# Update phase of a graph layer: rolled shifts, a new order of steps, and the last four tiles side by side

## The edit

Five things change.

1. Shifts. `head_b` is loaded by four DMAs from one and the same source, one to each 32 partitions, and `head_a` by a single DMA that shifts by one row for each 32 partitions (before: four DMAs with four shifts, and four equal ones). A pair takes 11 DMAs in place of 17, and moves the same bytes. The shift of a line is thereby reversed within each block, so the sums of the node phase are put in the same order: they get one more ScalarE copy and one more VectorE copy (`roll`) for each pair of heads before their transposes.
2. At the beginning the sync engine waits for the weights and signals them before it issues the loads of the first two pairs, and not after them; the bias `b3` gets a signal of its own, and the first mean of the messages is made ahead of the other constants.
3. In a turn, the first layer is cut in two halves with the transposes of `o` between them, and the second layer comes before the transposes of `z` on TensorE. On VectorE the finishing tile's residual and statistics (which wait for the projection) and the routing's counts come ahead of the first head product; the last steps of y also.
4. The loop ends after 25 turns. The last four tiles are finished next to each other, each in a PSUM bank of its own.
5. Buffers: `xr`, `z`, `row` and `both` have four copies, `oT` and `zT` two.

```diff
                     for k in range(2):
                         b = 2 * (g % 2) + k
-                        at = (2 * j + k) * TW
-                        for q in range(4):
-                            sp.dma_start(head_a[b][q * HD:(q + 1) * HD, 0:width], qT_d[at:at + HD, n0:n0 + width]).then_inc(head_in[b], 16)
-                            sp.dma_start(head_b[b][q * HD:(q + 1) * HD, :, 0:width],
-                                         bass.AP(tensor=qT_d.tensor, offset=qT_d.offset + (at + q) * N + n0, ap=[[N, HD], [4 * N, FB], [1, width]])).then_inc(head_in[b], 16)
+                        at = (2 * j + k) * TW * N + n0
+                        for line in range(LINES):
+                            sp.dma_start(head_b[b][line * HD:(line + 1) * HD, :, 0:width],
+                                         bass.AP(tensor=qT_d.tensor, offset=qT_d.offset + at + (LINES - 1) * N, ap=[[N, HD], [LINES * N, FB], [1, width]])).then_inc(head_in[b], 16)
+                        sp.dma_start(head_a[b][:, 0:width],
+                                     bass.AP(tensor=qT_d.tensor, offset=qT_d.offset + at, ap=[[N, LINES], [N, HD], [1, width]])).then_inc(head_in[b], 16)
...
+                sp.wait_ge(w["in"], 16 * w["loads"])
+                sp.sem_inc(s["w_loaded"], 1)
                 load_xT(0)
                 load_pair(0)
+                load_xT(1)
                 load_pair(1)
-                load_xT(1)
                 load(0)
                 load(1)
-                sp.wait_ge(w["in"], 16 * w["loads"])
-                sp.sem_inc(s["w_loaded"], 1)
...
# TensorE, one turn
-                for t in TURNS:
+                for t in range(NT):
                     f, e = finishing(t), routing(t)
+                    first_layer(t, 0)
                     if f is not None:
                         turn_o(f)
-                    if t < NT:
-                        first_layer(t)
+                    first_layer(t, 1)
                     if f is not None:
                         project(f)
                     if e is not None:
                         count(e)
...
                     if t + 1 < NT:
                         aggregate(t + 1)
+                    second_layer(t)
                     if f is not None:
                         turn_z(f)
-                    if t < NT:
-                        second_layer(t)
-                        turn_y(pairs_of(t)[-1])
+                    turn_y(pairs_of(t)[-1])
                     if f is not None:
                         gate(f)
...
# VectorE, one turn (as it stands after the change)
+                    if t:
+                        first = start_y(t - 1)
+                        divide(pairs_of(t - 1)[-1])
+                        centre_y(t - 1, first)
+                    if e is not None:
+                        route(e)
...
+                    if f is not None:
+                        start_z(f)
+                    if e is not None:
+                        fill(e)
+                    if t:
+                        end_y(t - 1, first)
+                    if made:
+                        head(made[-1], 0)
+                    if f is not None:
+                        centre_z(f)
+                    if made:
+                        head(made[-1], 1)
+                    if e is not None:
+                        place(e)
+                    if t + 1 < NT:
+                        mean(t + 1)
+                    if f is not None:
+                        end_z(f)
...
# ScalarE, one turn (as it stands after the change)
+                    if t:
+                        root1(t - 1)
+                    relu(t, 0)
+                    if f is not None:
+                        copy_oT(f)
+                    if t:
+                        scale_y(t - 1)
+                    relu(t, 1)
...
# TensorE, after the turns
+                for f in range(CLOSE, NT):
+                    turn_o(f)
+                for f in range(CLOSE, NT):
+                    project(f)
+                count(CLOSE - 1)
+                turn_z(CLOSE)
+                turn_z(CLOSE + 1)
+                gate(CLOSE)
...
# node phase, last steps: ScalarE, VectorE
+                    nc.scalar.activation(pair[j % 2][:, :, HD:ROLL], pair[j % 2][:, :, 0:ROLL - HD], ACT.Copy).then_inc(pair_ready, 1)
...
+                for j in range(H // 2):
+                    dve.wait_ge(pair_ready, j + 1)
+                    if j >= 2:
+                        dve.wait_ge(pair_turned, j - 1)
+                    nc.vector.tensor_copy(roll[j % 2][:, :].rearrange("e (b u i) -> e b u i", b=FB, u=LINES), rolled(pair[j % 2])).then_inc(roll_ready, 1)
...
+def rolled(pair):
+    whole = pair[:, :, :]
+    return bass.AP(tensor=whole.tensor, offset=whole.offset + (LINES - 1) * ROLL, ap=[list(whole.ap[0]), [LINES * ROLL, FB], [1 - ROLL, LINES], [1, HD]])
```

More of the change, by code:

```diff
@@ L39 @@
 FB = NF // P
+LINES = P // HD
+ROLL = HD + LINES - 1
 VW = HD + 1
@@ L282, in node_phase @@
         sharp = l.sb("sharp", [P, 2 * H])
-        pair = [l.sb(f"pair{j}", [P, NF]) for j in range(2)]
+        pair = [l.sb(f"pair{j}", [P, NF // HD, ROLL]) for j in range(2)]
+        roll = [l.sb(f"roll{j}", [P, NF]) for j in range(2)]
         by_row = l.sb("by_row", [P, 2, TW])
@@ L982, in update_phase @@
         o = l.sb("o", [P, 2 * FIN, D])
-        oT = l.sb("oT", [P, 2, P])
+        oT = [l.sb(f"oT{p}", [P, 2, P]) for p in range(2)]
         cnt = l.sb("cnt", [P, P])
@@ L988, in update_phase @@
         y = l.sb("y", [P, FIN, D])
[L989 to L995, removed]
+        xr = [l.sb(f"xr{b}", [P, D]) for b in range(FIN)]
+        z = [l.sb(f"z{b}", [P, D]) for b in range(FIN)]
+        zT = [l.sb(f"zT{p}", [P, 2, P]) for p in range(2)]
+        stats1, mv1, rstd1, shift1 = l.sb("stats1", [P, 6]), l.sb("mv1", [P, 2]), l.sb("rstd1", [P, 1]), l.sb("shift1", [P, 1])
+        stats2 = [l.sb(f"stats2{p}", [P, 6]) for p in range(2)]
+        mv2 = [l.sb(f"mv2{p}", [P, 2]) for p in range(2)]
+        rstd2 = [l.sb(f"rstd2{p}", [P, 1]) for p in range(2)]
+        shift2 = [l.sb(f"shift2{p}", [P, 1]) for p in range(2)]
         logits = l.sb("logits", [P, NE])
@@ L1004, in update_phase @@
         row_f = l.sb("row_f", [P, 2])
-        row = [l.sb(f"row{p}", [P, 2], I32) for p in range(2)]
+        row = [l.sb(f"row{b}", [P, 2], I32) for b in range(FIN)]
         ps_a = [l.ps(f"ps_a{p}", [P, WIDE]) for p in range(2)]
         ps_y = l.ps("ps_y", [P, FIN, 2, TW])
-        ps_h = [l.ps(f"ps_h{j}", [P, 4, P]) for j in range(2)]
+        ps_h = [l.ps(f"ps_h{j}", [P, 512]) for j in range(2)]
         ps_o = l.ps("ps_o", [P, 512])
@@ L1024, in update_phase @@
         tail_in = [l.sem(f"tail_in{p}") for p in range(2)]
-        stored = [l.sem(f"stored{p}") for p in range(2)]
-        placed = [l.sem(f"placed{p}") for p in range(2)]
+        stored = [l.sem(f"stored{b}") for b in range(FIN)]
+        placed = [l.sem(f"placed{b}") for b in range(FIN)]
         def rows_of(t):
@@ L1087, in _, with first_layer @@
                     if f is not None:
[L1088 to L1094, removed]
+                        store(f)
+                for f in range(CLOSE, NT):
+                    store(f)
+                for b in range(FIN):
+                    sp.wait_ge(stored[b], 32 * ((NT + FIN - 1 - b) // FIN))
             @block.tensor
             def _(pe):
-                def first_layer(t):
+                def first_layer(t, half):
                     p, r = t % 2, rows_of(t)
[L1100 to L1104, removed]
+                    if half == 0:
+                        pe.wait_ge(xT_in[p], 16 * (t // 2 + 1))
+                        pe.wait_ge(s["agg_ready"], t + 1)
+                    if t:
+                        pe.wait_ge(s["hT_ready"], 2 * (t - 1) + half + 1)
+                    for j in range(4 * half, 4 * half + 4):
                         for k in range(3):
-                            last = nc.tensor.matmul(ps_h[j // 4][:, j % 4, 0:r], w3[:, k, j * P:(j + 1) * P],
+                            last = nc.tensor.matmul(ps_h[half][:, j % 4 * P:j % 4 * P + r], w3[:, k, j * P:(j + 1) * P],
                                                     xT[p][:, k, 0:r] if k < 2 else aggT[p][:, 0:r], start=(k == 0), stop=(k == 2))
-                        if j % 4 == 3:
-                            last.then_inc(s["mlp1_done"], 1)
+                    last.then_inc(s["mlp1_done"], 1)
                 def second_layer(t):
@@ L1125, in aggregate @@
                         pe.wait_ge(s["agg_ready"], t)
-                    if routing(t - 1) is not None:
-                        pe.wait_ge(s["filled"], 2 * routing(t - 1) + 2)
+                        if routing(t - 1) is not None:
+                            pe.wait_ge(s["filled"], 2 * routing(t - 1) + 2)
                     for k in range(FB):
@@ L1192, in gate @@
                     for k in range(2):
```

(137 more changed lines are left out.)

248 lines of the change are left out of this document (128 added, 120 removed).

## The computation

```python
# graph part of a node
agg = segment_sum(relu([xn[src], edge_attr] @ W1 + b1) @ W2 + b2, dst) / count
h   = relu([xn, agg, u] @ W3 + b3) @ W4 + b4
gnn = layernorm(h + xn) * gamma + beta
# attention part, per head; qn has 32 components
kv_mod = einsum('ni,nj,ne->ije', kn, kn, vN)          # second order
kv     = einsum('nd,ne->de', kn, vN)
y = A * einsum('ni,nj,ije->ne', qn, qn, kv_mod) + scale**2 * B * (qn @ kv) + scale**4 * C * vsum
mix = (y[1:] / y[0]) @ Wproj.T + bproj
x = x + gnn + mix
# experts
z = layernorm(x); top2 of z @ gate_w + gate_b; x = layernorm(x + weighted experts(z))
```

## Where the time went without the edit

| | us |
|---|---|
| median of 3 runs | 1774.64 (1773.58 to 1776.55) |
| the profiled execution's own time | 1769.89 |
| its span in the profile | 1768.1 |
| TensorE busy (matmul) | 1532.1 (87%) |
| VectorE busy | 1079.3 (61%) |
| ScalarE busy | 552.4 (31%) |
| edge phase's last addition, and the first DMA of the update phase | 854.94, 856.27 |
| last instructions of the update phase's GpSimd, and the next phase's first | 1383.40, 1393.63 |

### Its profile

One profiled execution on the slowest core, in us unless ns is written; L12 is line 12 of the kernel. 1 busy time (PEld: TensorE's weight loads), 2 busy tenths in 40 slices (PEclk: granted clock), 3 DMA queues, 4 the chain that ended last, 5 costly groups with the idle time before them and its releaser, 6 DMA issues. The chain is left out here.

```text
span 1768.1 us, 26592 instructions
## 1 busy us (share of the span) xinstructions
PE 1532.1 (87%) x7494; PEld 894.2 (51%) x7495; DVE 1079.3 (61%) x2166; ACT 552.4 (31%) x1167; POOL 586.4 (33%) x643
## 2 busy tenths in 40 slices
PE   4999998679999999999349999999997179999786
PEld 2444443223333333333147767676674069999632
DVE  5888885346666666666325677777775534444266
ACT  1232322334444444444102222323232023332232
POOL 3000000677777777777000001010102412222175
PEclk9999998889999999999669999999997589999955
DMA  2222231888888888887259999888871378222154
GB/s 92 84 86 86 83 95 45 273 280 262 266 259 266 257 268 263 253 259 250 70 125 202 200 216 216 212 212 199 217 189 52 109 248 285 73 71 68 53 153 136
DMA packets 181014, 310.99 MB, mean 176 GB/s; under 512 B 30279, under 2 KB 107452, under 8 KB 180940
## 3 DMA queue, kind: packets, MB, share of 16 engines
q1 hardware_dynamic: 129084, 169.58, 35.6%
q0 software_dynamic: 42640, 132.14, 23.7%
q10 hardware_dynamic: 9216, 8.39, 1.5%
HBM read 264.31 MB, written 45.69 MB: 175 GB/s over the span
## 5 line engine op out<-in xcount | busy, mean ns | idle before, releaser
L747 POOL DMA_INDIRECT e_hid<-proj_kept,n_src x416 | 398.1, 957 | 408.6 <-issue 403.7
L762 PE MATMUL e_ps_h<-n_w1b,e_attr 128*128 128x512 f32 x832 | 391.8, 612 | 29.7 <-DMA e_attr<-in_attrT 20.3
L844 DVE TENSOR_TENSOR e_hid<-e_ps_h,e_hid 128x1024 f32<-128x1024 f32 x207 | 251.1, 1223 | 156.1 <-PE e_ps_h L762 126.2
L876 ACT ACTIVATE e_hid<-e_hid 128x1024 f32<-128x1024 f32 x207 | 218.7, 1057 | 297.2 <-DVE e_hid L844 295.4
L762 PEld LDWEIGHTS e_ps_h<-n_w1b,e_attr 128*128 128x128 f32 x832 | 150.3, 191 | 273.8 <-issue 187.4
L1467 POOL DMA_INDIRECT rows_kept<-u_z,u_row x50 | 50.7, 1013 | 474.7 <-ACT u_z L1272 464.7
L1304 DVE TENSOR_TENSOR u_head_b<-u_head_a,u_head_b 128x2048 f32<-128x2048 f32 (+2 forms) x56 | 112.7, 2018 | 72.3 <-DMA u_head_b<-qT_kept 72.1
L1733 ACT ACTIVATE m_hT<-m_ps_h,w_b 128x128 f32<-128x128 f32 x256 | 73.2, 369 | 197.8 <-PE m_ps_h L1694 197.8
L1106 PE MATMUL u_ps_h<-u_xT,v_w 128*128 128x128 f32 (+1 forms) x800 | 124.9, 280 | 10.9 <-issue 9.9
L1694 PEld LDWEIGHTS m_ps_h<-m_zT,m_w_tile 128*128 128x128 f32 x1024 | 125.9, 194 | 4.9 <-DVE m_zT L1761 1.7
L1694 PE MATMUL m_ps_h<-m_zT,m_w_tile 128*128 128x128 f32 x1024 | 126.5, 277 | 1.0 <-DVE m_zT L1761 1.0
(11 more groups left out here) (265 smaller groups left out, 1899.7 us busy)
## 6 DMA issues: line engine op xcount, KB each, us to landing
u_head_b<-qT_kept SPq DMA_DIRECT2D x160, 256.0 KB, 6.9
e_attr<-in_attrT SPq DMA_DIRECT2D x34, 768.0 KB, 6.3
w_w<-in_ew SPq DMA_DIRECT2D x32, 512.0 KB, 5.6
u_head_a<-qT_kept SPq DMA_DIRECT2D x160, 64.0 KB, 6.6
m_z<-rows_kept ACTq DMA_DIRECT2D x64, 128.0 KB, 2.0
outs_kept<-m_y POOLq DMA_DIRECT2D x64, 128.0 KB, 2.2
u_head_b<-qT_kept SPq DMA_DIRECT2D x32, 218.5 KB, 5.2
e_hid<-proj_kept,n_src POOLq DMA_INDIRECT x416, 4.0
```

Source lines behind the costliest of these rows:

```text
L747: nc.gpsimd.indirect_dma_start(out=hid[slot][0:r, lane, :], out_offset=None, in_=d["proj"][:, :], in_offset=bass.IndirectOffsetOnAxis(ap=c ...
L762: last = nc.tensor.matmul(ps_h[j][0:r, lane % 2, :], attr[p][:, at:at + r], w1b[:, :], start=True, stop=True)
L844: last = nc.vector.tensor_tensor(hid[slot][:, 2 * j:2 * j + 2, :], ps_h[j][:, :, :], hid[slot][:, 2 * j:2 * j + 2, :], ALU.add)
L876: last = nc.scalar.activation(hid[slot][:, 2 * j:2 * j + 2, :], hid[slot][:, 2 * j:2 * j + 2, :], ACT.Relu)
```

## A guess before measuring

It took the update phase as bound by the sync engine at its start, TensorE in the middle and a serial four-engine chain in the drain: 1774.6 - 26 - 9.5 + 8 + 2.5 = 1749.6 us; forecast 1749, range 1730 to 1764.

## On the chip

Slower: a run takes 2.8% more time than it did.

| | before, us | after, us |
|---|---|---|
| median | 1774.11 | 1824.11 (1819.14 to 1832.99, 4 runs) |
| ratio | | 1.0285, 95% interval 1.0242 to 1.0329 |
| span of the profiled execution | 1768.1 | 1824.2 |

The change makes the kernel 2.85% slower. Here is where the 56.1 us of the two spans lie. A turn is read from one matmul, the one on `tail` that opens the attention of the tile.

What follows compares the result with a forecast made beforehand.

Steps and rivals of the forecast that it cites:

- the one on the DMAs: Update phase's steady turns: the DMA, 0.90 busy, is not the limit there; shorter issue of the pairs gives a few us.
- The start: Start of the update phase: earlier weights signal and shorter issue bring the first full-width load from 909 to 882-884, gaining 26 us.
- the signal's 21 us: Start of the update phase: the signal for the weights comes about 21 us earlier, 877.75 to 856.3.
- The steady turns: Update phase's middle: VectorE waiting for the projection makes a 17.1 us loop against about 16.3 average; costs 8 us.
- The drain: End of the update phase: the last four tiles overlap, so VectorE's chain takes 27 us in place of 36.3, gaining 9.5.
- The node phase: End of the node phase: two copies more in its chain, costing 2.5 us.
- The rival named by the prediction: Update phase: full DMA queues take back the start's gain, VectorE's loop costs 1.5 us a turn; about 1782 us, slower 0.04.

## Afterwards

### Why the prediction was wrong

It forecast 1749 us, faster, by an early start, an overlapped drain and slightly longer turns. The kernel took 1824.11 us, where the kernel before took 1774.11. The step that failed is the one on the DMAs. The prediction set nothing against joining the loads into fewer DMAs, and only counted the issues saved, since the DMA, "0.90 busy, is not the limit there". The runs show that this joining costs 90 us.

**The main cause.** The small operand of a head product, `head_a` (256 KB), is loaded by a single DMA whose source pattern begins with a dimension of 4, and by the packets such a DMA is carried by four of the 16 DMA engines. No view shows the engines one by one. What shows it:
- With that load alone split into four DMAs of 32 rows, and all else of the change kept, the kernel took 1733.95 us, 90 us less. Put alone into the kernel before, a single DMA of this kind, its source repeated and not shifted, made it 1863.39 us, 88 us more. So neither the new order of the steps nor the shifted source is the cause.
- It is not that the DMA is large, or issued last, or has one dimension more. Issued ahead of the large loads it left the kernel at 1815.08 us. Two DMAs of half the size in its place, with a leading dimension of 2, made it 1896.22 us (one run each). Three row loads of 128 KB in the kernel before, given a leading dimension of 2, took it to 1907.55 us; given one of 16, 1778.44 us, which can't be told from the 1772.92 us of the kernel before (ratio 1.0022, 0.9999 to 1.0045).
- The packets fit that count of engines: with the single DMA 3361 fewer, 28 x (6 x 16 + 2 x 12) = 3360; with three DMAs a tile on two engines 1008 fewer, 24 x 3 x 14; with a leading dimension of 16 none.

A pair of heads is 2816 KB, 176 KB for each engine if spread evenly. With `head_a` on four engines these carry (2816 - 512) / 16 + 512 / 4 = 272 KB, with the turn's other transfers 328 KB. As an estimate: in the kernel before, where the share stood at 1.01 (950 to 1000 us), 213 GB/s make 13.0 KB (of 1024 bytes) a us for each engine, and at this rate 328 KB take 25 us. The turns grew from 17.98 to 22.10 us, and the second head product waited up to 9.1 us. After such a wait TensorE came back at half of its clock: in the turn looked at, the way from the first layer to the attention took 8.55 us where it took 6.52 after a turn without one. The mean share of busy DMA engines fell meanwhile, from 0.90 to 0.82 between 1100 and 1150 us, and so hid it. An average over 16 engines does not show the fullest four. What the Trainium skill states of the number of engines (the largest up to 16 that divides the slowest dimension of both patterns, in "DMA: Bandwidth & Descriptors", section "Why a DMA increments its semaphore by 16 and not by 1") agrees with the three packet counts.

**The start: forecast 26 us, came 13.1.** That is the time from the phase's first DMA to the attention of turn 1 (a turn is counted from the matmul on `tail` that opens its attention), 79.2 us before and 66.1 after. The signal for the weights did come early (TensorE began at 861.02, before at 877.75), and the first full-width load was issued at 887.62, near the 882 to 884 that were forecast, before at 908.73. But its first product began 14.3 us after that issue, where it had been 8.7 us (908.73 to 917.47). With the small operand split in four it was 8.4 us again (898.11 to 906.54), but the issue came later, for the four issues of `head_a` come back: there the sync engine issued without a pause from 859 to 914, and from the first DMA to turn 1 it was 64.8 us. That the signal's 21 us and more would last into the turns was not right in either. (The prediction counted 39 issues ahead of the signal; the trace has 40.)

**The steady turns: the loop was right, the size and sign of its effect were not.** The prediction said that VectorE, having to wait for the projection, closes a loop of 17.1 us. With the DMAs spread evenly the turns were 17.08 us: 6.6 from the first layer to the projection's end, 9.8 of VectorE through both products to the mean without a stop, and 0.6 for the gate. The gate stands between the mean and the next first layer and was not in the sum, whose terms (6.6, 4.6 and 5.7) add up to 16.9. TensorE by itself was nearly as long, busy for 49.4 of 50 us. But the prediction compared this with an average turn before of 16.3 us; the matmuls on `tail` give 17.98. The turns before alternated between 16.6 and about 19 us, since head products waited for DMAs, so already there the DMAs were in part the limit. The term is not plus 8 us (and 0.8 us over 20 turns would be 16, not the 11 that it counted) but about minus 17 (384.8 against 401.4 us over 23 turns), once the DMAs are even. Which part of the change takes these older waits away was not tried.

**The drain: right.** Forecast 36.3 to 27 us of VectorE, measured 26.1, of which it was busy for all but 3.3; the next phase starts 9.1 us sooner after the last turn's attention, forecast 9.5. **The node phase: right.** The first VectorE instruction of the edge phase came at 319.79 where it was 317.47, plus 2.3 us; forecast 2.5. Counted from the phase's first large product, the four traces with the old node phase give 276.7 to 277.1 us and the four with the new one 278.7 to 279.6.

**The rival named by the prediction** (slower if full DMA queues take back the start's gain, while VectorE's loop costs more) had the DMAs in view but not the uneven load: the slower kernel came, while the start kept half of its gain and VectorE's loop, at 17.08 us, was shorter than the old average turn. Its 1782 us does not follow from its terms, which give 1774.6 - 9.5 + 2.5 + 20 x 1.5 = 1797.6.

**With the DMAs even the forecast would have held by luck.** The 1733.95 us lie inside its 1730 to 1764, but through two misses against each other: start and node phase together gained 12 us and not 23.5, and the turns gained 17 where they were to lose 8.

### What to carry to other kernels

Before several DMAs are joined into one, look at the slowest dimension of both of its patterns. With a dimension of 4 or 2 there (four shifted copies, a broadcast in front, two halves) the DMAs of this case left most engines out, by their packets. Where DMAs are near their limit, keep one DMA for each copy, or put a dimension of 16 outermost, which cost nothing here. The count of packets under 512 B told it in each of these profiles: compare it before and after. And take the mean length of a turn from one marker over many turns, not from one turn, when waits come and go with double buffers.

### What the runs showed of the hardware that was not expected

- Fewer DMA packets of the same bytes can mean a slower transfer: 177653 against 181014 packets, and 1824.11 against 1733.95 us.
- What a few engines carry in a us is not settled. 328 KB a turn on four engines took 22.10 us. If the three row loads fall on the same two engines, these carry (3712 - 384) / 16 + 384 / 2 = 400 KB, and the turn took 23.33 us, so 14.8 and 17.1 KB a us and engine, estimates by these counts. With `head_a` in two DMAs it would be 456 KB in 23.93 us, 19.1. Either fewer busy engines are each faster, or the DMAs don't share the two; which engines several such DMAs take was not tried.
- When TensorE had waited in these turns, its granted clock fell: after 2.6 us of work in the 10 us from 1119 to 1129 it was 0.50 between 1130 and 1134, the lower of the clock's two levels (1.2 and 2.4 GHz), and four first-layer matmuls took 1.11 us where they take 0.64. That adds some 2 us to the turn after a wait (in the one looked at, 8.55 against 6.52 us from the first layer to the attention).
